# One-layer ViT tower on one core: expert first layer split 128 + 64, and products of ones in TensorE's waits

## What was changed

The first layer of the routed experts is cut into depth 128 and depth 64. The depth-128 part goes as before, in two column halves. The depth-64 part is held twice: the first 384 columns of the weights on partitions 0 to 63 and the last 384 on partitions 64 to 127, so that four products (two groups, two column ranges) stand on four quarters of the array. The token rows are loaded with their last 64 values twice. The row of ones is gone: the bias of each group is loaded from HBM, broadcast over 64 rows, into one of four tables by ScalarE's DMA queue, and VectorE adds it while it moves the result from PSUM to SBUF. ScalarE applies the gelu in SBUF, and takes over the copy of the transposed hidden values from VectorE. Beside this, TensorE runs products of ones (128x128 by 128x128, results unused): four after each of the first four shifts of the tokenizer's bias products, sixteen after the sums of squares, and three ahead of the probability transposes in four attention pairs.

```diff
+            def keep_busy(n, bank):
+                for _ in range(n):
+                    nc.tensor.matmul(ps[:, bank, 0:P], ones[:, :], ones[:, :], start=True, stop=True)
...
+                if f < SHIFTS - 1:
+                    keep_busy(4, 3)
             mm.then_inc(bias4_mm, 1)
...
             mm.then_inc(sq4_mm, 1)
+            keep_busy(16, 3)
...
                 dots(s)
+                if s >= 4:
+                    keep_busy(3, 7)
                 probs_T(s - 3)
...
             def load_tile(s):
                 wait(sp, xT_mm, s - 1)
-                sp.dma_start(xg[s % 2][:, 0, :], xg_dram[s * P:(s + 1) * P, 0:D]).then_inc(xg_in[s % 2], 16)
+                sp.dma_start(xg[s % 2][:, 0, 0:D], xg_dram[s * P:(s + 1) * P, 0:D]).then_inc(xg_in[s % 2], 16)
+                sp.dma_start(xg[s % 2][:, 0, D:D + DC], xg_dram[s * P:(s + 1) * P, P:D]).then_inc(xg_in[s % 2], 16)
...
             def up(s):
...
-                wait(pe, f1_ev, s)
+                wait(pe, biased, s)
                 for c in range(2):
                     cols = slice(c * 384, (c + 1) * 384)
-                    for k, (n, w) in enumerate(((DH, w1a), (DH + 1, w1b))):
-                        nc.tensor.matmul(ps[0:GS, c, 0:384], xT[par][0:n, k, 0:GS],
-                                         w[0:n, bass.ds(e, 1), cols], start=(k == 0), stop=(k == 1))
-                        mm = nc.tensor.matmul(ps[GS:P, c, 0:384], xT[par][0:n, k, GS:P],
-                                              wb1[par][0:n, k, cols], start=(k == 0), stop=(k == 1))
+                    nc.tensor.matmul(ps[0:GS, c, 0:384], xT[par][:, 0, 0:GS],
+                                     w1a[:, bass.ds(e, 1), cols], start=True, stop=False)
+                    nc.tensor.matmul(ps[GS:P, c, 0:384], xT[par][:, 0, GS:P],
+                                     wb1[par][:, 0, cols], start=True, stop=False)
+                lo, hi = slice(0, DC), slice(DC, P)
+                for out_, x, w in ((ps[0:GS, 0, 0:384], xT[par][lo, 1, 0:GS], wb1[par][lo, 1, 384:768]),
+                                   (ps[0:GS, 1, 0:384], xT[par][hi, 1, 0:GS], wb1[par][hi, 1, 384:768]),
+                                   (ps[GS:P, 0, 0:384], xT[par][lo, 1, GS:P], wb1[par][lo, 1, 0:384]),
+                                   (ps[GS:P, 1, 0:384], xT[par][hi, 1, GS:P], wb1[par][hi, 1, 0:384])):
+                    mm = nc.tensor.matmul(out_, x, w, start=False, stop=True)
                 mm.then_inc(f1_mm, 1)
...
-            for i in range(2):
-                ins = nc.vector.memset(xT[i][DH:DH + 1, 1, :], 1.0)
-            ins.then_inc(set_up, 1)
...
             def second_up(s):
+                first = dve.value_load(texi[0:1, 2 * s:2 * s + 1], min_val=0, max_val=EXP - 2)
+                second = dve.value_load(texi[0:1, 2 * s + 1:2 * s + 2], min_val=0, max_val=EXP - 2)
                 wait(dve, f1_mm, s - 1)
-                for k, (n, w) in enumerate(((DH, w1a), (DH + 1, w1b))):
-                    ins = nc.vector.tensor_copy(wb1[s % 2][0:n, k, :], w[0:n, bass.ds(e, 1), :])
-                ins.then_inc(wb1_ready, 1)
+                nc.vector.tensor_copy(wb1[s % 2][:, 0, :], w1a[:, bass.ds(second, 1), :])
+                nc.vector.tensor_copy(wb1[s % 2][:, 1, 0:384], w1b[:, bass.ds(second, 1), :])
+                nc.vector.tensor_copy(wb1[s % 2][:, 1, 384:768], w1b[:, bass.ds(first, 1), :])\
+                    .then_inc(wb1_ready, 1)
...
+            def add_bias(s):
+                par = s % 2
+                dve.wait_ge(f1_mm, s + 1)
+                dve.wait_ge(bias_in[s % 4], 32 * (s // 4 + 1))
+                wait(dve, f2T_mm, s - 1)
+                nc.vector.tensor_tensor(out=hs[par].rearrange("p (c m) n -> p c (m n)", c=2), in0=ps[:, 0:2, 0:384],
+                                        in1=b1_t[s % 4].rearrange("p (c n) -> p c n", c=2), op=ALU.add)\
+                    .then_inc(biased, 1)
...
             for s in range(TILES):
                 if s + 2 < TILES:
                     second_up(s + 2)
+                if s + 1 < TILES:
+                    add_bias(s + 1)
+                if s + 2 < TILES:
                     xT_out(s + 2)
                 if 1 <= s < TILES - 1:
                     y_out(s - 1)
-                hT_out(s)
                 if 1 <= s < TILES - 1:
                     second_down(s + 1)
...
+            def gelu(s):
+                act.wait_ge(biased, s + 1)
+                nc.scalar.activation(hs[s % 2], hs[s % 2], ACT.Gelu).then_inc(f1_ev, 1)
+            def hidden_out(s):
+                act.wait_ge(f2T_mm, s + 1)
+                wait(act, f2_mm, s - 1)
+                b = hidden_bank(s)
+                nc.scalar.activation(hT[s % 2].rearrange("p (c m) n -> p c (m n)", c=2),
+                                     ps[:, b:b + 2, 0:384], ACT.Copy).then_inc(f2T_ev, 1)
+            def load_bias(s):
+                wait(act, biased, s - 3)
+                for g in range(2):
+                    e = act.value_load(texi[0:1, 2 * s + g:2 * s + g + 1], min_val=0, max_val=EXP - 2)
+                    act.dma_start(b1_t[s % 4][GS * g:GS * g + GS, :],
+                                  b1[0, bass.ds(e + 1, 1), :].broadcast_to([GS, FF])).then_inc(bias_in[s % 4], 16)
+            act.wait_ge(texp_done, 1)
+            for s in range(4):
+                load_bias(s)
+            gelu(0)
             for s in range(TILES):
-                act.wait_ge(f1_mm, s + 1)
-                wait(act, f2T_mm, s - 1)
-                nc.scalar.activation(hs[s % 2].rearrange("p (c m) n -> p c (m n)", c=2), ps[:, 0:2, 0:384],
-                                     ACT.Gelu).then_inc(f1_ev, 1)
+                if s + 1 < TILES:
+                    gelu(s + 1)
+                hidden_out(s)
+                if s + 4 < TILES:
+                    load_bias(s + 4)
```

More of the change, by code:

```diff
@@ L17 @@
 D = 192
-DH = D // 2
+DC = D - 128
 XL = 8
@@ L101, in constants, with build @@
     return t
-def build(nc, xk, pk, ph, lnw, lnb, pb, wqkv, scale, wout, bout, ws, bs, w1, w1c, b1, w2, b2, b1c, consts, out):
+def build(nc, xk, pk, ph, lnw, lnb, pb, wqkv, scale, wout, bout, ws, bs, w1, w1d, w1c, b1, w2, b2, b1c, consts, out):
     fp32 = mybir.dt.float32
@@ L151, in build @@
         w1a = region_experts[:, 0:EXP * FF].rearrange("p (e f) -> p e f", e=EXP)
-        w1b = region_experts[:, EXP * FF:2 * EXP * FF].rearrange("p (e f) -> p e f", e=EXP)
-        w2s = region_experts[:, 2 * EXP * FF:A_W].rearrange("p (e m d) -> p e m d", e=EXP, m=FM)
+        W1B, W2, BT = EXP * FF, EXP * FF + (EXP + 1) * FF // 2, EXP * FF + (EXP + 1) * FF // 2 + EXP * FM * D
+        w1b = region_experts[:, W1B:W1B + COMMON * FF // 2].rearrange("p (e f) -> p e f", e=COMMON)
+        w1b_common = region_experts[:, W1B + COMMON * FF // 2:W2]
+        w2s = region_experts[:, W2:BT].rearrange("p (e m d) -> p e m d", e=EXP, m=FM)
+        b1_t = [region_experts[:, BT + i * FF:BT + (i + 1) * FF] for i in range(4)]
         cst = sb("cst", [P, CONST_W])
@@ L240, in build @@
         at = 0
-        xg = [take2(D, "p (a d) -> p a d", a=1) for _ in range(2)]
+        xg = [take2(D + DC, "p (a d) -> p a d", a=1) for _ in range(2)]
         xT = [take2(2 * P, "p (k n) -> p k n", k=2) for _ in range(2)]
@@ L329, in build @@
         ag_in = [sem(f"common_in{i}") for i in range(2)]
+        bias_in = [sem(f"expert_bias_in{i}") for i in range(4)]
+        biased = sem("expert_bias_added")
         empty_set, wb1_ready, wb2_ready, bias4_mm, bias4_ev, sq4_mm = (sem(n) for n in (
@@ L374, in _ @@
             sp.dma_start(w1a[:, COMMON], w1c[:, 0]).then_inc(common_up_in, 16)
-            sp.dma_start(w1b[:, COMMON], w1c[:, 1]).then_inc(common_up_in, 16)
+            sp.dma_start(w1b_common, w1c[:, 1]).then_inc(common_up_in, 16)
             sp.dma_start(w2s[:, COMMON], w2[:, 0]).then_inc(common_down_in, 16)
-            sp.dma_start(w1b[0:DH, 0:COMMON], w1[DH:D, 1:EXP]).then_inc(w1_in, 16)
-            sp.dma_start(w1b[DH:DH + 1, 0:COMMON], b1[:, 1:EXP]).then_inc(w1_in, 16)
+            sp.dma_start(w1b[:, :, :], w1d).then_inc(w1_in, 16)
             sp.dma_start(w2s[:, 0:COMMON], w2[:, 1:EXP]).then_inc(w2_in, 16)
             sp.wait_ge(v_mm, PAIRS)
-            sp.dma_start(w1a[0:DH, 0:COMMON], w1[0:DH, 1:EXP]).then_inc(w1_in, 16)
+            sp.dma_start(w1a[:, 0:COMMON], w1[0:P, 1:EXP]).then_inc(w1_in, 16)
             sp.wait_ge(scattered, 16 * TT)
@@ L675, in tile_T @@
                 par = s % 2
-                pe.wait_ge(xg_in[par], 16 * (s // 2 + 1))
+                pe.wait_ge(xg_in[par], 32 * (s // 2 + 1))
                 wait(pe, xT_ev, s - 1)
                 for k in range(2):
-                    mm = nc.tensor.transpose(ps[0:DH, (4, 7)[par], k * P:(k + 1) * P],
-                                             xg[par][:, 0, k * DH:(k + 1) * DH], const("ident"))
+                    mm = nc.tensor.transpose(ps[:, (4, 7)[par], k * P:(k + 1) * P],
```

(26 more changed lines are left out.)

## What the kernel has to compute

```
h = tokenizer(x)                                   # shifted patches, layer norm, projection
h = h + attention(layernorm(h))                    # 12 heads of 64
xt = layernorm(h)
route_prob = softmax(xt @ Ws + bs); p = max(route_prob); routes = argmax(route_prob)
hid = gelu(xt @ W1[e] + b1[e])                     # [192] x [192, 768], bias b1, exact gelu
out_e = hid @ W2[e] + b2[e]                        # [768] x [768, 192]
final = common * scaling            where routes == 0
        p * out_sel + (1 - p) * common   elsewhere
h = h + final
```

## The kernel as it stood

| what | value |
|---|---|
| time, median of 3 runs | 212.42 us (212.37 to 215.26) |
| profiled execution: its own time | 213.0 us |
| profiled execution: span | 211.2 us |
| TensorE matmul busy | 169.9 us (80%) |
| VectorE busy | 144.4 us (68%) |
| ScalarE busy | 67.3 us (32%) |
| GpSimd busy | 70.1 us (33%) |
| mean granted TensorE clock | 0.947 |

### One profiled run, no edit

The page is one execution under the profiler, slowest core; times in us unless marked ns, Lnnn a source line. Parts: engine busy times, 40 slices in busy tenths (PEclk is TensorE's granted clock), DMA queues, the critical chain, the costliest instruction groups (busy, mean ns, idle before and its releaser), DMA issues.

```text
span 211.2 us, 4703 instructions
## 1 busy us (share of the span) xinstructions
PE 169.9 (80%) x1707; PEld 129.7 (61%) x1707; DVE 144.4 (68%) x579; ACT 67.3 (32%) x126; POOL 70.1 (33%) x76
## 2 busy tenths in 40 slices
PE   0016683998899978877799988988999999999970
PEld 0012233996799957766688977886855555566660
DVE  0568997647677999999988768787425466555330
ACT  0007816100465535555344461651003111011100
POOL 4000840042100266565663212008400344543341
PEclk9999555899999999999889999999999999999998
DMA  5999996000699993000002970001172312110120
GB/s 136 249 236 259 282 392 243 0 2 0 210 292 226 313 436 146 0 5 2 3 3 61 233 157 0 2 3 38 51 187 53 78 41 47 47 40 19 37 59 19
DMA packets 8332, 24.31 MB, mean 115 GB/s; under 512 B 3011, under 2 KB 5774, under 8 KB 7862
## 3 DMA queue, kind: packets, MB, share of 16 engines
q1 hardware_dynamic: 7318, 22.00, 36.4%
q0 software_dynamic: 992, 2.02, 3.6%
HBM read 21.10 MB, written 2.91 MB: 114 GB/s over the span
## 4 chain that ended last, share of the span: by engine, by line
PE 53%; DVE 30%; DMA 6%; issue 5%; DVEq 1%; ACT 1%; POOL 1%; SPq 1%; POOLq 1%
PE ps L692 10%; PE ps L715 7%; DVE region_tokenizer L804 6%; PE ps L468 6%; PE ps L499 6%; DMA region_tokenizer<-xk_dram 5%; DVE work L920 5%; PE ps L585 4%; PE ps L742 4%; PE ps L512 3%; DVE work L909 3%; PE ps L704 3%; DVE work L906 2%; PE ps L531 2%; PE ps L522 2%
## 5 line engine op out<-in xcount | busy, mean ns | idle before, releaser
L692 PE MATMUL ps<-region_experts,work 96*64 (+1 forms) x64 | 22.4, 492 | 0.2
L694 PE MATMUL ps<-second_up_w,work 96*64 96x384 f32 (+1 forms) x64 | 22.4, 492 | 0.0
L1300 ACT ACTIVATE work<-ps 128x768 f32<-128x768 f32 x8 | 6.5, 810 | 47.2 <-PE ps L694 47.2
L468 PE MATMUL ps<-region_tokenizer 120*128 120x192 f32 (+1 forms) x80 | 15.0, 358 | 4.1 <-DVE region_tokenizer L804 4.1
L512 PE MATMUL ps<-cst,pblk 128*72 128x128 f32 x96 | 13.1, 291 | 6.3 <-POOL pblk L1361 6.3
L715 PE MATMUL ps<-region_experts,work 128*64 x96 | 17.0, 329 | 0.5 <-DVE work L1128 0.5
L717 PE MATMUL ps<-second_down_w,work 128*64 128x192 f32 x96 | 17.1, 329 | 0.0
L468 PEld LDWEIGHTS ps<-region_tokenizer 120*128 120x128 f32 (+1 forms) x80 | 13.3, 200 | 5.6 <-issue 5.5
L1400 POOL DMA_INDIRECT work<-acc_scratch,row_i x8 | 10.7, 1344 | 16.0 <-DMA out_dram<-work 13.8
L920 DVE MATCH_REPLACE8 work<-work 128x36 f32<-128x36 f32 x96 | 16.0, 179 | 0.0
L1408 POOL DMA_INDIRECT out_dram<-work,row_i x8 | 7.9, 990 | 22.7 <-DVE work L1137 20.2
(11 more groups left out here) (175 smaller groups left out, 451.1 us busy)
## 6 DMA issues: line engine op xcount, KB each, us to landing
region_experts<-w_dram SPq DMA_DIRECT2D x2, 2304.0 KB
region_experts<-w_dram SPq DMA_DIRECT2D x1, 4608.0 KB, 28.1
region_tokenizer<-pk_dram SPq DMA_DIRECT2D x5, 576.0 KB, 15.8
wq_s<-wqkv_dram SPq DMA_DIRECT2D x1, 2304.0 KB, 19.9
region_tokenizer<-xk_dram SPq DMA_DIRECT2D x4, 540.0 KB, 7.6
xg_scratch<-work SPq DMA_DIRECT2D x2, 388.0 KB
region_experts<-w1c_dram SPq DMA_DIRECT2D x2, 384.0 KB, 4.3
work<-xg_scratch SPq DMA_DIRECT2D x8, 96.0 KB, 2.1
```

The source lines that it names most:

```text
L468: mm = nc.tensor.matmul(ps[o:o + rows(t), PROJ_BANK[t], 0:D], xc[0:ROWS, s, t * P:t * P + rows(t)], weff[0:ROWS, s, :], start=(s < parts), ...
L692: nc.tensor.matmul(ps[0:GS, c, 0:384], xT[par][0:n, k, 0:GS], w[0:n, bass.ds(e, 1), cols], start=(k == 0), stop=(k == 1))
L694: mm = nc.tensor.matmul(ps[GS:P, c, 0:384], xT[par][0:n, k, GS:P], wb1[par][0:n, k, cols], start=(k == 0), stop=(k == 1))
```

## Forecast, written ahead of the run

The prediction took TensorE to bound the expert tiles. Tiles 5.2, start and copies -1.8, attention 1.8 and front 1.0 summed to 6.2 us gained, so 206.2 us, within 203 to 210.

## Timing with the edit

The edit saved 1.1% of the run time.

The changed kernel took 211.17 us in the median of 20 runs (208.89 to 214.73), the kernel before 212.52 us (211.45 to 215.26). The ratio is 0.989 (95% interval 0.987 to 0.992): 1.1% faster, about 2.3 us, where 6.2 us were forecast. The ratio leaves out executions over 1.5% above the fastest of their kernel, so it is not the quotient of the two medians. In a second series on one chip it was 0.990 (0.986 to 0.994).

A forecast was written before the change was run, and what follows sets the result against it.

The forecast's parts named there:

- TensorE bounds the tiles, before and after: Expert tiles: TensorE is busy for all 15.00 us; VectorE and ScalarE stay below 5 us a tile, so TensorE still ends each.
- The quarter arrays save 0.65 us a tile, eight times, 5.2 us: Expert tiles' first layer: four quarter arrays run together at the cost of one product pair, saving 0.65 us per tile, 5.2 us.
- Doubled row loads and the bias tables cost 1.5 us at the start of the tiles, longer copies 0.3: Ahead of the first tile: four row loads for two and 1.6 MB of bias tables cost 1.5 us; longer copies 0.3 us.
- Holding the clock in attention gives 1.8 us: Behind attention: work around the probability transposes is slow; products of ones fit in idle time ahead and could give 1.8 us.
- Holding the clock in front gives 1.0 us: First projection tile, 4.60 us against 2.60 later: products of ones hold the clock; only 1.0 of 2.0 us counted.
- the sum: Whole kernel: tile saving, start costs, attention and front added up, 5.2 - 1.8 + 1.8 + 1.0 = 6.2 us.

## Review

### Why the prediction was wrong

The main cause: the new expert layer gives back nearly all it gains. Alone it measured 1.000 of the kernel before (0.995 to 1.005), where 3.4 us were forecast for it: its tiles gain 2.9 us instead of 5.2, and their start loses 2.5 us instead of 1.8. What the change did gain (0.989, 0.987 to 0.992) hangs on the products of ones in front: without these, and with all the rest, the kernel measured 1.004 (0.999 to 1.008).

- **TensorE bounds the tiles, before and after: right from tile 2 on.** It is busy for 15.00 of 15 us in both. The work moved to VectorE and ScalarE doesn't end a tile in the steady state.
- **The quarter arrays save 0.65 us a tile, eight times, 5.2 us: mis-sized, and the larger miss of the expert part.** The four quarter arrays do run together, but their eight pieces take 0.81 us where a pair's two pieces take 0.65, so the first layer goes from 2.74 to 2.25 us and a tile from 6.00 to 5.52. The Trainium skill, TensorEngine Tiling (Array Packing), Tiling Modes, says that different tiles can execute in parallel; the trace agrees, at 0.81 us for work that one after another would take an estimated 2.6 (eight pieces of 0.32). And the gain comes only where tiles follow one another at TensorE's pace: from tile 2 to tile 7 the changed kernel gains 2.4 us, behind them 0.5. That is 2.9, not 5.2.
- **Doubled row loads and the bias tables cost 1.5 us at the start of the tiles, longer copies 0.3: mis-sized.** The start lost 2.5 us: 2.1 ahead of tile 0 and 0.4 up to tile 2. Of this 1.1 us is the bias traffic, where 1.5 were charged: with the tables loaded once in attention, from fixed experts, the way from the row numbers to tile 0 fell from 16.3 to 15.2 us. Under that traffic the loads of tile 0's rows landed 4.0 us behind their first issue, and TensorE waited for them; without it they landed in 2.2 us, though still doubled, and it didn't wait. The scatter ahead of them also landed later under that traffic, 10.6 us behind the row numbers against 8.1 without it, but in the kernel before it took 10.2. The other 1.4 us, where 0.3 were charged, is VectorE: it has one register load more and longer copies per tile, and does those of tile 0 ahead of the small copies that the common expert's second layer waits for. TensorE waits there for 1.32 us in place of 0.36. Ahead of tile 2 it waits for VectorE again, for 1.29 us. VectorE's share is read from the traces; no run took it away. A single row load in place of two wasn't tried either.
- **Holding the clock in attention gives 1.8 us: the step failed.** The prediction took the low clock behind the last score products for a trait of that place. The kernel without any product of ones crosses it in 5.7 us, as fast as with them; its clock fell elsewhere, from 92.0 to 95.5 us. Of the eleven profiles only that of the kernel before takes longer there (7.3 us). And with attention's products alone beside the expert layer nothing was gained (1.004).
- **Holding the clock in front gives 1.0 us: too small.** Taking the front's products out cost 1.4%, about 3 us. The clock is full from 22 to 36 us with them and low without, as they were meant to do; the projection itself still runs at the low clock in some executions, after TensorE's wait of some 2.6 us for the folded weights. Where the 3 us lie isn't seen in the two profiles compared, whose spans differ by 0.4 us only: executions differ in where the clock falls, and a profile is one of them. The Trainium skill, TensorE: Matmul & The Clock Gate, Part 1, calls the moment at which the clock rises variable from run to run; the traces show the same of its fall: in three executions of the changed kernel it was low from 36.6 to 40.0 us, from 36.8 to 40.2 us, and from 129.1 to 136.0 and 156.4 to 163.3 us. Ahead of the first two TensorE had waited 2.5 and 2.8 us for the folded weights, ahead of 156.4 us it had waited for the rows of tile 0, and ahead of 129.1 us it was busy for 3.39 of 4.00 us.
- **The parts don't add up, though the sum took it that they do.** The kernel before with the products of ones alone measured 1.008 and 1.000 on two chips. In both profiles TensorE stops for 1.7 and 1.2 us at the same matmul of attention, under the expert weight loads; with these held back the stop is gone, yet the kernel still measured 1.003. So why they pay only beside the new expert layer stays open.

The forecast gain of 6.2 us was thus 3.9 us too large. The expert layer was put at 3.4 us and measured none alone; attention was put at 1.8 and measured none; the front was put at 1.0 and measured about 3, for a reason that the profiles don't show, so that it is luck that the forecast didn't miss by more. These make 3.0 us against the 2.3 measured, and the rest lies within the intervals, which reach about 1 us to either side.

### What to carry to other kernels

A saving per tile is worth its number of undisturbed periods, less what its new inputs do to the start: look at what runs on the DMA engines just ahead of the first tile, beside the loads that it waits for, and at what the copying engine must finish before that. A low clock in one profile isn't a property of the place where it shows; look at several executions before charging a gain for holding it up. Parts of a change are to be timed alone as well as together: here 1.000 and 1.008 or 1.000 became 0.989.

### What the runs showed of the hardware

- Adding matmuls moved a stop of TensorE's queue into view: 1.7 and 1.2 us behind the 43rd of the 48 matmuls of one block, in two executions of the kernel before with the products of ones, and none with the large weight loads held back. A 16 KB packet of the instruction queue moves ahead of this block. It began 0.35 and 0.8 us ahead of it where TensorE stopped, about 6 us with the loads held back, and 2.5 to 2.8 us in five executions with the new expert layer, which don't stop though the DMA engines are as full. The Trainium skill, Runtime: NRT & Kernel Launch, Instruction fetch mechanics, says that instructions come in blocks of 16 KiB through a DMA queue of the sequencer and that crossing a block is mostly hidden; here, if it is that, it wasn't. That the stop is a late fetch is inferred from its place and the packet's time, not shown.
- Sixteen loads of 192 KB broadcast from HBM landed 3.8 us behind their issue in the median. With the first eight of them beside it, a scatter landed 3.4 to 4.9 us behind the start of its last issue in five executions, and 2.2 without them in two.
- The clock was granted at half rate for 6.9 us, from 130.7 us on, in a stage where TensorE was busy without a gap (130 to 138 us, mean 0.57, busy 8.00 of 8.00 us); ahead of the fall it was busy for 3.39 of 4.00 us. In the kernel before it was as busy at that place (3.39 of 4.00 us from 128 to 132 us), and the clock stayed at 1.00.
